# A mixed LoRA feed-forward block: mixing weights loaded once, one x load moved, LoRA-B in five full products and shared 32-row tiles

## What was changed

- The mixing weights are loaded once, on 32 partitions, where four copies lay on 128; GpSimd and VectorE copy them from there to the four diagonal blocks.
- The load of x2 comes ahead of the LoRA-A weights. ScalarE and VectorE split group 1 before the first half of those weights, and the turn of group 0 comes after the base products of group 1 on high weights.
- LoRA-B's 224 rows times three products are 672 rows, five times 128 and 32. The first 128 rows take three full products. The other 96 rows, as three thirds t0, t1, t2 of 32 rows, are packed: one product holds hi by hi of t0, t1, t2 and hi by lo of t0; one holds lo by hi of t0, t1, t2 and hi by lo of t1. What is left, hi by lo of t2, is a product of 32 rows. It is kept in `gT_third`, a quarter of the partitions for each of four groups, and run for groups 0 to 3, 4 to 7, 8 to 11 and 12 to 14 together (`lora_thirds`), each on its own 32 rows and into its own bank; group 15 has its own, in two halves.
- For this, LoRA-B is loaded as four tiles of 128 rows in two loads, ScalarE copies two pieces of 32 rows per group (`gT_moved`), and VectorE gates in two instructions and takes the low part in two. A bank of `out_ps` now stays in use until its four groups are done: there are four such banks and four result buffers instead of three and two, one bank `hl_ps` instead of two, and `finish` comes up to four groups later.

The diff, cut to its core:

```diff
-        mix_w = sb("mix_w", [P, NUM_COND, C])
+        mix_w = sb("mix_w", [C, NUM_COND, C])
...
+        lb_mix = sb("lb_mix", [P, 4, D_OUT], F32R)
...
+        gT_third = sb("gT_third", [P, P], F32R)
...
+        hl_ps = ps("hl_ps", [P, 512])
...
+        hl_of = [out_ps[3] if g == 1 else hl_ps for g in range(GROUPS)]
...
+            load_x(2)
...
-            load_x(2)
...
-            sp.dma_start(lb[0:EK], lora_b_v).then_inc(lb_loaded, 16)
+            for n in range(2):
+                sp.dma_start(lb[:, 2 * n:2 * n + 2, :], lora_b_v[:, 2 * n:2 * n + 2, :]).then_inc(lb_loaded[n], 16)
...
-                                                 mix_w[own, bass.ds(picks[b], 1), :].rearrange("p a d -> p (a d)"))
+                                                 mix_w[:, bass.ds(picks[b], 1), :].rearrange("p a d -> p (a d)"))
...
-            for g in range(3, GROUPS):
+            place(3, 0)
+            pool.wait_ge(blocks_placed, 4)
+            pool.wait_ge(lb_hi_ready, 2)
+            nc.gpsimd.tensor_tensor(lb_mix[:, 3, :], lb[:, 3, :], lb_mix[:, 3, :].bitcast(F32), ALU.subtract
+                                    ).then_inc(lb_third_ready, 1)
+            pool.wait_ge(lb_third_ready, 1)
+            for g in range(4, GROUPS):
...
             def turned_hi(g):
+                i = g % QUAD
+                third = slice(i * Q, (i + 1) * Q)
                 act.wait_ge(turned, g + 1)
...
-                    act.wait_ge(out_done, g)
+                    act.wait_ge(lora_done, g)
                     act.wait_ge(gT_lo_ready, g)
-                nc.scalar.copy(gT_hi[0:EK], gT_ps[0:EK, :, 0:P]).then_inc(gT_hi_ready, 1)
...
+                nc.scalar.copy(gT_hi[:], gT_ps[:, :, 0:P]).then_inc(gT_hi_ready, 1)
+                act.wait_ge(gT_hi_ready, g + 1)
+                nc.scalar.copy(gT_lo[3 * Q:P, 1, :], gT_hi[Q:2 * Q, 1, :].bitcast(F32)).then_inc(gT_moved, 1)
+                if i == 0 and g > 0:
+                    act.wait_ge(out_done, g // QUAD)
+                nc.scalar.copy(gT_third[third, :], gT_hi[2 * Q:3 * Q, 1, :].bitcast(F32)).then_inc(gT_moved, 1)
+            def lb_round(n):
+                act.wait_ge(lb_loaded[n], 16)
+                nc.scalar.copy(lb_mix[:, 2 * n:2 * n + 2, :], lb[:, 2 * n:2 * n + 2, :]).then_inc(lb_hi_ready, 1)
...
+            mixed_hi(1)
...
-            mixed_hi(1)
...
-            act.wait_ge(lb_loaded, 16)
-            nc.scalar.copy(lb_hi[0:EK], lb[0:EK]).then_inc(lb_hi_ready, 1)
+            lb_round(0)
...
+            lb_round(1)
...
-                nc.vector.scalar_tensor_tensor(gated[:].rearrange("p (e r) -> p e r", r=RANK), h_ps[g % 2], norm[:, 0:1],
+                nc.vector.scalar_tensor_tensor(gated[:, 0:ER].rearrange("p (e r) -> p e r", r=RANK), h_of[g], norm[:, 0:1],
                                                gate[:].unsqueeze(2).broadcast_to([P, E, RANK]),
+                                               ALU.mult, ALU.mult)
+                nc.vector.scalar_tensor_tensor(gated[:, ER:2 * P].rearrange("p (e r) -> p e r", r=RANK),
+                                               h_of[g][:, AGAIN, :], norm[:, 0:1],
+                                               gate[:, AGAIN].unsqueeze(2).broadcast_to([P, Q // RANK, RANK]),
                                                ALU.mult, ALU.mult).then_inc(gated_ready, 1)
...
-                    dve.wait_ge(out_done, g)
-                nc.vector.tensor_tensor(gT_lo[0:EK], gT_ps[0:EK, :, 0:P], gT_hi[0:EK].bitcast(F32), ALU.subtract
-                                        ).then_inc(gT_lo_ready, 1)
+                    dve.wait_ge(lora_done, g)
+                nc.vector.tensor_tensor(gT_lo[:, 0, :], gT_ps[:, 0, 0:P], gT_hi[:, 0, :].bitcast(F32), ALU.subtract)
+                nc.vector.tensor_tensor(gT_lo[0:REST, 1, :], gT_ps[0:REST, 1, 0:P], gT_hi[0:REST, 1, :].bitcast(F32),
+                                        ALU.subtract).then_inc(gT_lo_ready, 1)
             def finish(g):
-                dve.wait_ge(out_done, g + 1)
...
+                dve.wait_ge(out_done, g // QUAD + 1)
...
                                         ).then_inc(result_ready, 1)
+            def lb_low(k, p0):
+                dve.wait_ge(lb_hi_ready, k // 2 + 1)
...
+                nc.vector.tensor_tensor(low, lb[p0:P, k, :], lb_mix[p0:P, k, :].bitcast(F32), ALU.subtract
+                                        ).then_inc(lb_lo_ready, 1)
...
                 if n == 0:
...
+            lb_low(0, 0)
+            lb_low(1, 3 * Q)
...
-            dve.wait_ge(lb_hi_ready, 1)
-            nc.vector.tensor_tensor(lb_lo[0:EK], lb[0:EK], lb_hi[0:EK].bitcast(F32), ALU.subtract
-                                    ).then_inc(lb_lo_ready, 1)
+            lb_low(2, 3 * Q)
...
-            finish(0)
...
+                if g % QUAD == 0:
+                    finish(g - QUAD)
...
-                if g < LAST:
-                    finish(g - 1)
-                    if g + 2 < GROUPS:
-                        mixed_lo(g + 2)
-                    turned_lo(g)
-                else:
-                    turned_lo(g)
-                    finish(g - 1)
...
+                if g == LAST:
+                    finish(LAST - 3)
+                    finish(LAST - 2)
+                elif g >= QUAD and g % QUAD in (1, 2):
+                    finish(g - 3)
+                if g + 2 < GROUPS:
+                    mixed_lo(g + 2)
+                if g >= QUAD and g % QUAD == 0:
+                    finish(g - 3)
+                turned_lo(g)
+            finish(LAST - 1)
...
-                    pe.wait_ge(gated_ready, g - 1)
+                    pe.wait_ge(gated_ready, g)
...
                     pe.wait_ge(gT_lo_ready, g)
-                for h in range(EC):
-                    last = nc.tensor.transpose(gT_ps[0:EK, h, 0:P], gated[:, h * EK:(h + 1) * EK], ident[:])
+                for h in range(2):
+                    last = nc.tensor.transpose(gT_ps[:, h, 0:P], gated[:, h * P:(h + 1) * P], ident[:])
                 last.then_inc(turned, 1)
...
                 if g == 0:
-                    pe.wait_ge(lb_hi_ready, 1)
                     pe.wait_ge(lb_lo_ready, 1)
                 pe.wait_ge(gT_hi_ready, g + 1)
+                nc.tensor.matmul(out_ps[bank][:, cols], gT_hi[:, 0, :], lb_mix[:, 0, cols], start=False, stop=False)
+                nc.tensor.matmul(out_ps[bank][:, cols], gT_hi[:, 0, :], lb_lo[:, cols], start=False, stop=False)
+                if g == 0:
+                    pe.wait_ge(lb_lo_ready, 2)
+                nc.tensor.matmul(out_ps[bank][:, cols], gT_hi[:, 1, :], lb_mix[:, 1, cols], start=False, stop=False)
                 pe.wait_ge(gT_lo_ready, g + 1)
-                for h in range(EC):
-                    nc.tensor.matmul(out_ps[bank][:, cols], gT_hi[0:EK, h, :], lb_hi[0:EK, h, cols],
-                                     start=False, stop=False)
-                    nc.tensor.matmul(out_ps[bank][:, cols], gT_hi[0:EK, h, :], lb_lo[0:EK, h, cols],
-                                     start=False, stop=False)
-                    last = nc.tensor.matmul(out_ps[bank][:, cols], gT_lo[0:EK, h, :], lb_hi[0:EK, h, cols],
-                                            start=False, stop=(h == EC - 1))
+                nc.tensor.matmul(out_ps[bank][:, cols], gT_lo[:, 0, :], lb_mix[:, 0, cols], start=False, stop=False)
+                if g == 0:
+                    pe.wait_ge(lb_lo_ready, 3)
+                pe.wait_ge(gT_moved, 2 * g + 2)
+                nc.tensor.matmul(out_ps[bank][:, cols], gT_lo[:, 1, :], lb_mix[:, 2, cols], start=False, stop=False
+                                 ).then_inc(lora_done, 1)
+            def lora_thirds(groups, banks, cols=slice(0, D_OUT)):
+                pe.wait_ge(lb_third_ready, 1)
+                for g, bank in zip(groups, banks):
+                    i = g % QUAD
+                    third = slice(i * Q, (i + 1) * Q)
+                    last = nc.tensor.matmul(out_ps[bank][:, cols], gT_third[third, :], lb_mix[third, 3, cols],
+                                            start=False, stop=True)
                 last.then_inc(out_done, 1)
...
             base_on_hi(0, 0)
+            base_on_hi(1, 1)
             turn(0)
-            base_on_hi(1, 1)
             base_on_lo(0, 0)
...
-                if g > 2:
-                    pe.wait_ge(result_ready, g - 2)
-                base_on_hi(g, g % 3)
-                base_on_lo(g, g % 3)
-                lora(g - 1, (g - 1) % 3)
-                if g + 2 < GROUPS:
-                    mix(g + 2)
+                if g % QUAD == 0:
+                    lora(g - 1, (g - 1) % QUAD)
+                    lora_thirds(range(g - QUAD, g), range(QUAD))
+                    if g + 2 < GROUPS:
+                        mix(g + 2)
+                if g == 3:
+                    pe.wait_ge(gated_ready, 2)
...
+                    pe.wait_ge(result_ready, g - QUAD + 1)
+                base_on_hi(g, g % QUAD)
+                base_on_lo(g, g % QUAD)
```

(157 more changed lines are left out.)

## The computation

```python
y = einsum('bct,bcd->bdt', x, weights[condition])        # 64 mixing products, each 32x32 on 32x512
yf = y.reshape(2048, 512)
logits = yf @ gate_W.T                                   # 28 experts
top_vals, top_idx = top_k(logits, 2)
gate = zeros((2048, 28)).at[rows, top_idx].add(softmax(top_vals))
h = einsum('nd,erd->ner', yf, lora_A) * (gate * 2.0)[:, :, None]   # rank 8: 28*8 = 224 values a row
out = x + (yf @ base_W.T + einsum('ner,eor->no', h, lora_B)).reshape(x.shape)
```

## Where the time went without the edit

| | before |
|---|---|
| median of 3 runs | 117.81 us (117.31 to 118.08) |
| profiled execution | 117.42 us, its span 115.6 us |
| TensorE: products, weight loads (beside them) | 111.0 us (96%) x690, 98.2 us (85%) x690 |
| VectorE, ScalarE, GpSimd busy | 61.5 us (53%), 27.1 us (23%), 18.1 us (16%) |
| granted TensorE clock | 9 in tenths in all 40 slices, mean 1.0 |
| mixing weights, loaded | 256.0 KB, 2.7 us from issue to landing |
| LoRA-B, loaded | 448.0 KB, 6.9 us from issue to landing |
| chain that ended last, by engine | PE 88%; DMA 4%; DVE 3% |

### One profiled run, no edit

How to read it: one execution, slowest core, us unless ns; L and a number is a source line. 1 busy time by engine, 2 the same in 40 slices (tenths; PEclk the granted TensorE clock), 3 DMA queues, 4 the chain that set the end, 5 groups by cost and what they waited for, 6 DMA issues and landing times.

```text
span 115.6 us, 2085 instructions
## 1 busy us (share of the span) xinstructions
PE 111.0 (96%) x690; PEld 98.2 (85%) x690; DVE 61.5 (53%) x202; ACT 27.1 (23%) x72; POOL 18.1 (16%) x72
## 2 busy tenths in 40 slices
PE   6889999999999999999999999999999999999990
PEld 6779688889898988989898898989888898988890
DVE  2177994726356292636538272644728264563651
ACT  4179323104021220402121040312113030211110
POOL 3516787002020100202020020200000000000000
PEclk9999999999999999999999999999999999999999
DMA  3999999302020020202011020201002020200204
GB/s 95 307 319 383 332 386 387 133 0 94 0 96 0 12 79 0 91 0 96 3 41 50 0 91 0 96 4 72 19 0 91 0 96 0 91 0 0 91 38 144
DMA packets 6267, 10.79 MB, mean 93 GB/s; under 512 B 658, under 2 KB 1426, under 8 KB 6258
## 3 DMA queue, kind: packets, MB, share of 16 engines
q1 hardware_dynamic: 6256, 10.68, 26.3%
q10 hardware_dynamic: 2, 0.00, 0.0%
HBM read 6.48 MB, written 4.19 MB: 92 GB/s over the span
## 4 chain that ended last, share of the span: by engine, by line
PE 88%; DMA 4%; DVE 3%; SPq 1%; issue 1%; DVEq 0%
PE out_ps L448 13%; PE out_ps L435 12%; PE out_ps L437 12%; PE yT_ps L405 10%; PE out_ps L469 7%; PE out_ps L471 6%; PE out_ps L473 6%; PE hl_ps L418 6%; PE hl_ps L422 6%; PE hl_ps L426 6%; DMA x_all<-x 4%; PE gT_ps L459 3%; PE out_ps L405 1%; DVE second L304 1%; SPq L148 1%
## 5 line engine op out<-in xcount | busy, mean ns | idle before, releaser
L435 PE MATMUL out_ps<-base_w_hi,y_hi 128*128 128x512 f32 (+1 forms) x68 | 25.7, 382 | 0.0
L437 PE MATMUL out_ps<-base_w_hi,y_lo 128*128 128x512 f32 (+1 forms) x68 | 25.5, 379 | 0.0
L330 DVE TENSOR_TENSOR result<-out_ps,x_all 128x512 f32<-128x512 f32 x15 | 10.4, 691 | 26.9 <-PE out_ps L473 26.8
L192 POOL COPY blocks<-mix_w 32x32 f32 x62 | 14.6, 235 | 52.0 <-PE yT_ps L405 46.8
L226 ACT CAST y_hi<-yT_ps 128x512 fp32r<-128x512 f32 x15 | 8.8, 587 | 55.3 <-PE yT_ps L405 55.3
L282 DVE TENSOR_TENSOR y_lo<-yT_ps,y_hi 128x512 fp32r<-128x512 f32 x15 | 10.4, 691 | 13.3 <-ACT y_hi L226 13.3
L448 PE MATMUL out_ps<-base_w_lo,y_hi 128*128 128x512 f32 (+1 forms) x68 | 17.3, 378 | 0.0
L405 PEld LDWEIGHTS yT_ps<-blocks,x_all 128*128 128x128 f32 x120 | 15.6, 191 | 1.8 <-DMA x_all<-x 0.7
L405 PE MATMUL yT_ps<-blocks,x_all 128*128 128x128 f32 x120 | 16.0, 276 | 0.3 <-DMA x_all<-x 0.2
L448 PEld LDWEIGHTS out_ps<-base_w_lo,y_hi 128*128 128x128 f32 x68 | 12.3, 188 | 2.5
L437 PEld LDWEIGHTS out_ps<-base_w_hi,y_lo 128*128 128x128 f32 x68 | 12.8, 188 | 2.0
(11 more groups left out here) (43 smaller groups left out, 102.2 us busy)
## 6 DMA issues: line engine op xcount, KB each, us to landing
x_all<-x SPq DMA_DIRECT2D x16, 256.0 KB, 7.1
out<-result SPq DMA_DIRECT2D x15, 256.0 KB, 2.0
base_w<-base_wT SPq DMA_DIRECT2D x4, 256.0 KB, 5.3
hl_w<-hl_wT SPq DMA_DIRECT2D x2, 252.0 KB, 4.5
lb<-lora_b SPq DMA_DIRECT2D x1, 448.0 KB, 6.9
mix_w<-mix_weights SPq DMA_DIRECT2D x1, 256.0 KB, 2.7
out<-result SPq DMA_DIRECT2D x2, 128.0 KB, 1.7
cond<-condition ACTq DMA_DIRECT2D x1, 0.2 KB
```

Source lines behind the costliest of these rows:

```text
L192: last = nc.gpsimd.tensor_copy(blocks[own, g % BLOCK_BUFS, own], mix_w[own, bass.ds(picks[b], 1), :].rearrange("p a d -> p (a d)"))
L435: nc.tensor.matmul(out_ps[bank][:, cols], y_hi[i][:, k, :], base_w_hi[:, k, cols], start=(k == 0), stop=False)
L437: nc.tensor.matmul(out_ps[bank][:, cols], y_lo[i][:, k, :], base_w_hi[:, k, cols], start=False, stop=False)
```

## Expected

TensorE was taken to bound the kernel, 111.0 us busy of a 115.6 us span. Gains of 1.7 us from the packing and 0.7 us at the start, 2.4 us together, gave 115.4 us, range 114.3 to 117.0.

## On the chip

The kernel now needs 0.55% more time.

The change made the kernel slower: median 118.3 us of 12 runs (117.82 to 118.78) against 117.8 us (117.31 to 118.44), ratio 1.0055 with a 95% interval of 1.0036 to 1.0074. By the ratio that is 0.65 us lost (0.55% of 117.8), by the medians 0.5 us, where 2.4 us were to be won.

A forecast was written before the change was run, and what follows sets the result against it.

The forecast's parts named there:

- 1.7 us won by the packing: LoRA-B products on TensorE: fifteen slots of 0.23 us go, 3.5 us; four 32-row sets give 1.8 us back.
- 0.7 us at the start: TensorE's waits for loads and group 0's turn shrink; a 0.51 us wait for the second weight half stays; 0.7 us counted.
- These stay off the path: More small VectorE and ScalarE operations per group cost nothing: engines idle about half the time or more, transposed tiles used late.
- the 32-row products of a set overlap: Four groups' leftover 32-row products run together on the four row quarters of TensorE's array; the estimate assumed they overlap.
- what a set costs: Each of four sets of 32-row products on TensorE: 0.45 us, two slots, for issuing and losses at its ends; 1.8 us together.
- The slower rival: 32-row products run in a row, 3.5 us return, result additions stall three quad boundaries, 2.1 us: 119.2 us; over 1% slower: 0.06.

The follow-up runs named there:

- new start alone: Kernel before with the changed kernel's loads, order of splits and turn of group 0, LoRA-B untouched: 117.12 us, 0.9968 of the kernel before.
- packing alone: Changed kernel with the start of the kernel before put back, so only the LoRA-B packing is left: 117.55 us, 1.0000 of the kernel before.
- full rows: Changed kernel with each 32-row product replaced by one of all 128 rows, output not the reference's: 119.58 us in a single execution.
- rounding moved ahead: Changed kernel with ScalarE's rounding of LoRA-B's second half put ahead of its work on group 0's turned tile: 118.15 us, 1.0050 of the kernel before.
- turn moved back: Changed kernel with the turn of group 0 again ahead of group 1's base products on high weights: 117.68 us, 1.0006 of the kernel before.

## Looking back

### Why the prediction was wrong

It forecast 115.4 us, from 1.7 us won by the packing and 0.7 us at the start; measured were 118.3 us against 117.8. The main cause of the slower time is a wait of 1.2 us at about 20 us, where TensorE stands idle for the gated tile of group 1. It comes from two parts of the change meeting: the turn of group 0 comes at 15.47 us instead of 13.29 (0.7 us of it because the base products began later in that execution, the rest from its new place), and the packing put more preparation of LoRA-B between that turn and the gating of group 1 on ScalarE and VectorE. The new start alone took 0.9968 of the time before and the packing alone 1.0000; together they took 1.0055. With the turn alone moved back to its place the kernel took 1.0006, and with two of VectorE's three low parts left out (a low part is what rounding to float32r leaves; ScalarE's rounding of the second half was moved ahead too) the wait vanished and it took 0.9974.

From the forecast to the result are 2.9 us. The profiles, one execution of each kernel, share them out about as follows: 1.35 us for the late turn of group 1 (1.58 us behind the last LoRA-B product instead of 0.23), 0.6 us for the sets of 32-row products, 0.55 us for the last group, and 0.3 us for the start (0.4 us won of 0.7).

- **"These stay off the path"** is the step that failed: the prediction priced the additional small operations of VectorE and ScalarE at nothing, since these engines are idle about half of the span or more and the transposed tiles are used late. That holds in the middle, where no wait appeared, but from 13.9 to 20.9 us VectorE was busy for 6.4 of 7.1 us, among it 2.05 us for three low parts of LoRA-B, where one operation of 1.22 us stood before, and a gating step of 1.08 us beside GpSimd's subtraction, which took 0.29 us in the same group before. Moving only ScalarE's rounding ahead left 0.87 us of the wait and 118.15 us. By the rows, 0.8 of the 1.2 us are that step's delay beside GpSimd, but no run took it out alone.
- **That the 32-row products of a set overlap** was right, **what a set costs** was too small: 0.45 us were estimated for the four 32-row products that are run together for four groups. Between the products of group 2 and those of group 15, thirteen groups save 13 x 0.23 = 3.0 us, but the stretch became only 1.23 us shorter, so each of the three sets in it costs 0.59 us, (3.0 - 1.23) / 3. With products of all 128 rows in place of the 32-row ones, the 0.09 us lost ahead of a set vanish, and the four, now 0.90 us, cost only 0.37 us more per set. The Trainium skill, "TensorEngine Tiling (Array Packing)", Key Properties, says that different tiles load and multiply in parallel and that a change of the tiling mode drains the engine. The trace agrees with the first (four in 0.51 us), and the second would account for the ends, which the runs show but don't take apart.
- **The last group was not priced.** Its 32-row products stand alone, one in each half of 256 columns, and overlap with no other. In the first half, the step from the last full product over the 32-row one is 0.52 us (112.47 to 112.99), where two full ones take 0.23 us. From its first LoRA-B product to the last addition the group took 2.19 us against 1.64 before, 0.55 us more; with full rows instead it took 1.64 us again. The stretch from the products of group 15 to the last addition grew by 0.94 us in all, from 7.57 to 8.51; the other 0.4 us are the set of groups 12 to 14 (0.62 us, less the slot of 0.23 us that group 14 saves). Outside the start the packing thus gained 0.29 us (1.23 - 0.94), and one LoRA-B slot of 0.23 us more in group 0: 0.5 us, not 1.7.
- **The start's 0.7 us** came otherwise than forecast. The kernel after shows no wait for x, but its mixing products ran slowly in that execution; where they ran fast, TensorE still waited 0.24 us (rounding moved ahead) and 0.30 us (new start alone) for x2, and some 0.3 us for the rounded LoRA-A weights, against 0.23 and 0.45 us for x before. The second half of the LoRA-A weights, issued at 3.1 us, landed at about 7.9 us before and after (4.8 us to landing), and the first half 0.9 us later (7.2 against 6.3 us). The queue moved 141 instead of 287 GB/s between 2 and 3 us, and the 192 KB taken from the mixing load did not bring the weights earlier. The new start alone, in its profile, reached the first base product 0.14 us later and group 2 0.27 us earlier: the moved turn of group 0 gained 0.4 us, the loads nothing. That is the 0.4 us by which the new start alone was faster.
- **The slower rival named in the prediction**, 32-row products in a row and TensorE waiting for result additions after each four groups, did not occur: four products of a set took 0.51 us, and the result additions appear in no wait of TensorE.

### What to carry to other kernels

An engine that is idle half of the span can still be full for the 7 us in which the pipeline fills: price new preparation in the stretch where it runs, by counting what stands ahead of the next thing that TensorE needs. When two moves share such a stretch, test them apart and together: here each was harmless alone. Products of 32 rows clearly paid only in sets of four, since a lone one cost more than a full product; and an additional operation on 32 partitions cost VectorE as much as one on 128.

### What the runs showed of the hardware

- A low part of 32 rows by 512 took 0.69 us on VectorE and one of 128 rows 0.67 us; beside GpSimd's subtraction the 32-row one took 1.16 us with the turn moved back and 1.67 us with the rounding moved ahead. The Trainium skill, "GPSIMD Engine Reference", Specifications, says that GpSimd shares its SBUF interfaces with VectorE, with contention where a VectorE operation has two inputs in SBUF; the trace agrees, with 0.69 against 1.67 us.
- TensorE's start ran at two rates. After warm-up products without a break, the first 16 mixing products took 3.06 us in the kernel after, 3.25 us with full rows and 2.00 us with the rounding moved ahead, whose programs are the same up to there. In the first two they step by 0.21 us at first and by 0.11 us later, in the third by 0.11 us throughout. The view gives a granted clock of 1.00 for all of it, but the trace's own record of the clock begins only at 6.58, 6.99 and 4.29 us in these three, just where the steps shorten (in the third at the end of the warm-up products); ahead of that the 1.00 is no reading. The eight that follow took 1.06 to 1.16 us, the rate of the middle of the kernel (1.05 us at a recorded clock of 1.00), which is the 2.4 GHz level; so the slow ones, at about half that rate, ran at the lower of the two levels, 1.2 GHz. The Trainium skill, "TensorE: Matmul & The Clock Gate", Part 1, says that the end of the slow phase varies from run to run of the same kernel; the trace agrees, with 2.00 to 3.25 us. So up to 0.7 us in the start of one profile can come from the execution alone. In the two profiles with the old order of loads the record begins at 3.64 and 3.81 us, in the six with the new one at 4.29 to 6.99 us; whether the order has a part in that is not shown.
